# Recommender MLP on one core: transposes leave PSUM through VectorE, and the last group of tiles ends as three and one

**Profile.** How to read it: one execution, slowest core, us unless ns; L and a number is a source line. 1 busy time by engine, 2 the same in 40 slices (tenths; PEclk the granted TensorE clock), 3 DMA queues, 4 the chain that set the end, 5 groups by cost and what they waited for, 6 DMA issues and landing times.

```text
span 477.7 us, 9393 instructions
## 1 busy us (share of the span) xinstructions
PE 470.3 (98%) x2304; PEld 406.7 (85%) x2304; DVE 302.6 (63%) x354; ACT 103.3 (22%) x176; POOL 350.0 (73%) x375
## 2 busy tenths in 40 slices
PE   7999999999999999999999999999999999999997
PEld 4888888898888888988888899888888898888866
DVE  6887766667565666667456666677566575657520
ACT  4810222222010222122002222203002222124023
POOL 5777777777777777777777777777777777777770
PEclk9999999999999999999999999999999999999996
DMA  7973444444423335345223434343344444433330
GB/s 186 219 190 30 66 66 68 66 67 71 66 28 68 56 40 100 33 68 105 30 28 67 62 33 67 67 68 68 66 29 65 36 60 68 28 30 27 27 26 5
DMA packets 23264, 30.43 MB, mean 64 GB/s; under 512 B 10741, under 2 KB 12813, under 8 KB 23210
## 3 DMA queue, kind: packets, MB, share of 16 engines
q0 software_dynamic: 11840, 12.15, 29.7%
q1 hardware_dynamic: 9778, 17.30, 12.3%
q10 hardware_dynamic: 1592, 0.39, 0.4%
HBM read 29.79 MB, written 0.01 MB: 62 GB/s over the span
## 4 chain that ended last, share of the span: by engine, by line
PE 96%; DVE 2%; ACT 1%; DMA 1%; issue 0%; ACTq 0%; DVEq 0%
PE pick_ps L649 76%; PE h_ps L726 11%; PE xt_ps L705 5%; PE h_ps L649 2%; PE spread_ps L735 1%; PE spread_ps L643 1%; DVE mask L440 1%; DMA field_ids<-n_r_sparse_features_dram 1%; DVE low L431 0%; ACT relu_h L599 0%; ACT xt_ps L585 0%; DVE picked L452 0%; ACT high L574 0%; PE h_ps L717 0%; PE pick_ps L705 0%
## 5 line engine op out<-in xcount | busy, mean ns | idle before, releaser
L393 POOL DMA_INDIRECT x<-L_rec_sparse_tables_dram,field_rows x320 | 302.0, 944 | 97.7 <-issue 96.5
L649 PE MATMUL pick_ps<-high,mask 128*128 128x448 f32 x896 | 331.3, 371 | 1.2 <-DVE picked L452 0.7
L649 PE MATMUL pick_ps<-low,mask 128*128 128x448 f32 x896 | 327.5, 365 | 0.5 <-DVE low L431 0.4
L452 DVE TENSOR_TENSOR picked<-pick_ps,one_hot 128x448 f32<-128x448 f32 x128 | 120.4, 943 | 130.2 <-PE pick_ps L649 130.1
L649 PEld LDWEIGHTS pick_ps<-high,mask 128*128 128x128 f32 x896 | 168.3, 188 | 15.2 <-ACT high L574 1.3
L649 PEld LDWEIGHTS pick_ps<-low,mask 128*128 128x128 f32 x896 | 168.5, 188 | 13.6 <-DVE low L431 1.2
L593 ACT COPY xt<-xt_ps 128x512 f32<-128x512 f32 (+1 forms) x56 | 32.2, 576 | 293.0 <-PE xt_ps L705 165.1
L460 DVE TENSOR_REDUCE x_kept<-picked 128x64 f32<-128x896 f32 x66 | 71.5, 1085 | 2.2
L440 DVE TENSOR_TENSOR mask<-spread_ps,held 128x896 fp32r<-128x896 f32 x65 | 70.1, 1080 | 0.0
L726 PE MATMUL h_ps<-xt,w 128*128 128x512 f32 (+1 forms) x116 | 61.0, 609 | 0.0
L431 DVE TENSOR_TENSOR low<-xt_ps,high 128x448 fp32r<-128x448 f32 x65 | 40.1, 617 | 22.1 <-ACT xt_ps L585 22.1
(11 more groups left out here) (56 smaller groups left out, 82.6 us busy)
## 6 DMA issues: line engine op xcount, KB each, us to landing
x_kept<-L_rec_sparse_tables_dram SPq DMA_DIRECT2D x896, 0.2 KB
table<-L_rec_sparse_tables_dram SPq DMA_DIRECT2D x28, 448.0 KB
x_kept<-L_rec_sparse_tables_dram ACTq DMA_DIRECT2D x640, 0.2 KB
x<-L_rec_sparse_tables_dram,field_rows POOLq DMA_INDIRECT x320, 3.3
table<-L_rec_sparse_tables_dram SPq DMA_DIRECT2D x7, 392.0 KB
w<-in_L_rec_W_dram SPq DMA_DIRECT2D x1, 896.0 KB, 8.9
x_kept<-L_rec_sparse_tables_dram,field_rows POOLq DMA_INDIRECT x18, 3.4
x<-in_L_rec_user_emb_dram,pair_rows POOLq DMA_INDIRECT x16
```

What stands on the lines that cost most here:

```text
L393: nc.gpsimd.indirect_dma_start(out=to, out_offset=None, in_=source, in_offset=bass.IndirectOffsetOnAxis(ap=rows, axis=0), element_offset=o ...
L452: nc.vector.tensor_tensor(picked[n % 2][:, :, s].rearrange("p e s -> p s e"), banks_of(n)[k][:, :half].rearrange("p (s e) -> p s e", e=emb ...
L649: return nc.tensor.matmul(banks_of(n)[b][:, :half], mask[n % MASKS][:, k, :], part[i % PARTS][:, b * half:(b + 1) * half], start=(k == 0 a ...
```

**Old kernel.**

- median of 3 runs: 480.26 us (479.56 to 480.73)
- profiled execution, own time: 479.54 us
- its span: 477.7 us
- granted TensorE clock, mean: 0.991
- TensorE busy: 470.3 us, 98%
- VectorE busy: 302.6 us, 63%
- ScalarE busy: 103.3 us, 22%
- GpSimd busy: 350.0 us, 73%

**Reference program.**

```python
# 2048 rows; two id columns and 26 sparse columns, embeddings of 64 float32
ue = user_emb[user_ids]                     # 125000 x 64
ie = item_emb[item_ids]                     # 125000 x 64
se = [sparse_tables[f][ids[:, f]] for f in range(26)]   # 26 x 12500 x 64
concat = concatenate([ue, ie, *se], -1)     # 2048 x 1792
h = relu(concat @ W1 + b1)                  # 1792 x 128
y = sigmoid(h @ W2 + b2)                    # 2048 x 1
```

**Patch.** Thirteen tiles of field 21 are copied rather than twelve (SP 7.5, ScalarE 5.5), the scanned tiles of it are the last two, and 369 gathers remain. Jobs done beside the scan are moved out of PSUM by VectorE, those left for the end by ScalarE. The last quad ends in one job of three tiles and one of a single tile. The first seven table slices have buffers of their own (four before). The first loads are issued in another order and from other queues, the slices of the first table in fewer pieces, and VectorE makes `one_hot` after the last low part rather than in between.

```diff
-SP_COPIES = [(t, 0, P) for t in (4, 5, 8, 9, 12, 2, 3)]
-ACT_COPIES = [(t, 0, P) for t in (6, 7, 10, 11, 13)]
+SP_COPIES = [(t, 0, P) for t in (0, 1, 4, 5, 8, 9)] + [(12, 0, 64), (10, 0, P)]
+ACT_COPIES = [(t, 0, P) for t in (2, 3, 6, 7)] + [(12, 64, P), (11, 0, P)]
...
-    scan = [(a, t) for a in range(tables) for t in range(tiles if a < tables - 1 else LAST_TILES)]
+    scan = [(a, t) for a in range(tables) for t in range(0 if a < tables - 1 else tiles - LAST_TILES, tiles)]
...
+    last = tiles - TOGETHER
     parts = [(c, q * TOGETHER, TOGETHER) for c in range(chunks) for q in range(quads)]
-    last = parts.index((final, tiles - TOGETHER, TOGETHER))
-    parts[last:last + 1] = [(final, t, 1) for t in range(tiles - TOGETHER, tiles)]
+    parts = [part for part in parts if part[0] < single_chunk and part[:2] not in ((final - 1, last), (final, last))] + \
+        [(final - 1, last, TOGETHER), (final, last, TOGETHER - 1), (final, tiles - 1, 1)] + [part for part in parts if part[0] >= single_chunk]
...
+        later = x_kept[1][:].rearrange("p t e -> p (t e)")
+        early = [later[:, :cols], later[:, cols:2 * cols], x[1][:].rearrange("p t e -> p (t e)")[:, :cols]]
...
             if rows == REACH:
-                return [(0, SPREAD, REACH), (SPREAD, P, REACH)]
+                return [(0, P, REACH)]
...
         def _(sp):
             sp.dma_start(pair_ids[:, 0, :], user_ids.rearrange("(p t) -> p t", p=P)).then_inc(pair_loaded, DMA_INC)
-            sp.dma_start(numbers[:], scan_numbers).then_inc(numbers_loaded, DMA_INC)
-            sp.dma_start(eye[:], ident).then_inc(eye_loaded, DMA_INC)
...
             for i in range(tables * SLICES):
-                if i >= LOADS:
+                if i >= SLICES:
-                    sp.wait_ge(low_ready, 2 * (i - LOADS) + 2)
+                    sp.wait_ge(low_ready, 2 * before_in_home(i)[-1] + 2)
...
+            for i in range(LOADS, SLICES):
+                nc.gpsimd.memset(load_to(i)[P - 32:, :], 0.0).then_inc(tail_clear, 1)
             pool.wait_ge(pair_rows_ready, 1)
...
+            def move(j):
+                dve.wait_ge(turned, j + 1)
+                if j >= 2:
+                    dve.wait_ge(multiplied, j - 1)
+                nc.vector.tensor_copy(xt[j % 2][:], xt_ps[:]).then_inc(moved_beside, 1)
...
                     add_up(n - 1)
                     if n + 1 < len(scan):
                         masks(n + 1)
+                for j in after[n - 1]:
+                    move(j)
                 if n in split_at:
                     low_part(split_at[n], 0)
...
             select(len(scan) - 1, 1)
             add_up(len(scan) - 1)
+            for j in after[len(scan) - 1]:
+                move(j)
+            dve.wait_ge(multiplied, few + 1)
+            nc.vector.tensor_copy(sums, h_ps[last_quad][:, (TOGETHER - 1) * P:]).then_inc(sums_moved, 1)
...
         def _(act):
...
+            act.dma_start(eye[:], ident).then_inc(eye_loaded, DMA_INC)
+            act.dma_start(numbers[:], scan_numbers).then_inc(numbers_loaded, DMA_INC)
...
             for n in range(len(scan)):
-                for j in after[n - 1] if n > 0 else []:
-                    move(j)
...
             for j in left:
                 move(j)
-                for q in finish_behind[j]:
-                    if q == last_quad:
-                        act.wait_ge(multiplied, closes[q] + 1)
-                        nc.scalar.copy(sums, h_ps[q][:]).then_inc(sums_moved, 1)
-                    else:
-                        relu(closes[q], q * TOGETHER, TOGETHER)
-                if j in alone:
-                    relu(j, jobs[j][1], 1)
+                if j in finish_behind:
+                    q = finish_behind[j]
+                    relu(closes[q], q * TOGETHER, TOGETHER)
+                if j == few:
+                    act.wait_ge(sums_moved, 1)
+                if j in (few, alone):
+                    relu(j, *jobs[j][1:])
...
             for j in left:
-                if j not in alone:
+                if j < few:
                     turn(j)
                     multiply(j - 1)
...
+            multiply(few - 1)
+            if few - 2 in finish_behind:
+                head(finish_behind[few - 2] * TOGETHER, TOGETHER)
+            turn(few)
+            if few - 1 in finish_behind:
+                head(finish_behind[few - 1] * TOGETHER, TOGETHER)
+            multiply(few)
+            turn(alone)
+            carry_over()
+            multiply(alone)
+            head(*jobs[few][1:])
+            head(*jobs[alone][1:])
```

More of the change, by code:

```diff
@@ L81, in rec_mlp @@
     sparse_rows = sparse_tables.rearrange("f v e -> (f v) e")
-    scan = [(a, t) for a in range(tables) for t in range(tiles if a < tables - 1 else LAST_TILES)]
+    scan = [(a, t) for a in range(tables) for t in range(0 if a < tables - 1 else tiles - LAST_TILES, tiles)]
     scan_at = {(SCANS[a], t): n for n, (a, t) in enumerate(scan)}
     singles = [(SINGLE_FIELD, t) for _, t in BLOCKS]
-    assert [t for _, t in singles] == list(range(LAST_TILES, LAST_TILES + len(singles)))
+    assert [t for _, t in singles] == list(range(len(singles)))
     split_at = {(a - 1) * tiles + (4 + 2 * k if k < SLICES - 1 else tiles - 1): a * SLICES + k for a in range(1, tables) for k in range(SLICES)}
@@ L135, in single_behind @@
                 if of == t:
-                    behind = max(behind, 2 + beside * rows_of(copies[:n + 1]) // rows_of(copies))
+                    behind = max(behind, 4 + beside * rows_of(copies[:n + 1]) // rows_of(copies))
         return behind
@@ L155, in rec_mlp @@
             now += GROUP_US
-    ready.sort(key=lambda r: (r[2][2] == 1, r[1] == len(scan), r[0]))
+    ready.sort(key=lambda r: (r[2][2] < TOGETHER, r[2][2] == 1, r[1] == len(scan), r[0]))
     left = range(len(jobs), len(jobs) + len(ready))
     jobs += [r[2] for r in ready]
-    alone = [j for j, job in enumerate(jobs) if job[2] == 1]
     job_at = {(c, t): j for j, (c, first, count) in enumerate(jobs) for t in range(first, first + count)}
+    few, alone = left[-2], left[-1]
+    assert jobs[few] == (final, last, TOGETHER - 1) and jobs[alone] == (final, tiles - 1, 1)
     split_before = {j: SLICES + sum(m <= n for m in split_at) for n in range(len(scan)) for j in after[n]}
@@ L165, in rec_mlp @@
     opens = [min(js) for js in quad_jobs]
[L168 to L178, removed]
+    closes = [max(j for j in js if j < few) for js in quad_jobs]
+    last_quad = quads - 1
+    finish_behind = {}
+    for q in sorted(range(last_quad), key=lambda q: closes[q]):
+        finish_behind[next(j for j in left if j > closes[q] and j not in finish_behind)] = q
+    ends = closes[:last_quad] + [few, alone]
+    assert closes[last_quad] == few - 1 and max(finish_behind) < few
+    finished = [(finish_behind[j] * TOGETHER, TOGETHER) for j in sorted(finish_behind)] + [jobs[few][1:], jobs[alone][1:]]
     with ExitStack() as ctx:
@@ L215, in rec_mlp @@
         table = [sb(f"table{r}", [P, cols]) for r in range(LOADS)]
+        later = x_kept[1][:].rearrange("p t e -> p (t e)")
+        early = [later[:, :cols], later[:, cols:2 * cols], x[1][:].rearrange("p t e -> p (t e)")[:, :cols]]
+        assert len(early) == SLICES - LOADS
         high = [sb(f"high{r}", [P, cols], F32R) for r in range(PARTS)]
@@ L240, in rec_mlp @@
         tail_clear = sem("tail_clear")
-        table_loaded = [sem(f"table_loaded_{r}") for r in range(LOADS)]
+        table_loaded = [sem(f"table_loaded_{r}") for r in range(SLICES)]
         pair_rows_ready = sem("pair_rows_ready")
@@ L254, in rec_mlp @@
         gathered_kept = [[sem(f"gathered_kept_{c}_{q}") for q in range(quads)] for c in range(kept)]
-        gathered_last = [sem(f"gathered_last_{t}") for t in range(TOGETHER)]
+        gathered_last = [sem("gathered_few"), sem("gathered_alone")]
         turned = sem("turned")
-        moved = sem("moved")
+        moved_beside = sem("moved_beside")
+        moved_left = sem("moved_left")
         multiplied = sem("multiplied")
@@ L295, in table_rows, with home_of, load_to, before_in_home @@
             return bass.AP(sparse_tables.tensor, at, [[per_holder * emb, end - first], [1, rows * emb]])
+        def home_of(i):
+            return i if i < SLICES else i % LOADS
+        def load_to(i):
+            return table[home_of(i)][:] if home_of(i) < LOADS else early[home_of(i) - LOADS]
+        def before_in_home(i):
+            return [m for m in range(i) if home_of(m) == home_of(i)]
         def loaded(i):
-            return sum(len(load_parts(m)) for m in range(i % LOADS, i + 1, LOADS)) * DMA_INC
+            return sum(len(load_parts(m)) for m in before_in_home(i) + [i]) * DMA_INC
         def banks_of(n):
@@ L318, in turned_in, with moved @@
             return pick_ps[0] if j in left and (j - left[0]) % 2 else xt_ps
+        def moved(j):
+            return (moved_left, j - left[0] + 1) if j in left else (moved_beside, j + 1)
         def sum_of(j):
```

(139 more changed lines are left out.)

**After the run.** New time over old: 1.0301, so slower.

The changed kernel takes 494.41 us (493.60 to 494.96), against 480.5 us of the kernel before beside it: a ratio of 1.0301, with a 95% interval of 1.0282 to 1.0320. That is 13.9 us slower; 477.1 us had been forecast.

What follows compares the result with a forecast made beforehand. TensorE, busy for 98% of the span, was taken to bound the kernel. 4.3 us saved at the end, less 0.8 for the last move and 0.3 at the start, gave 3.2 us saved: 477.1 us, between 475.3 and 479.5.

Steps and rivals of the forecast that it cites:

- only saves one gather on GpSimd: Thirteenth copied tile: saves one gather on GpSimd, which the end does not wait for; no time given for it.
- the middle would not move: During the scan: TensorE is busy for 98% of the span and scanned tiles stay 66, so no change.
- gave 0.3 us: At the start: table transfers come about 0.9 us earlier, beside the load of `field_ids`; 0.3 us lost.
- shrink to 5.1: At the end: one three-tile and one single-tile round replace four single-tile rounds, 9.4 to about 5.1 us, 4.3 saved.
- the 0.8 us more that were forecast: Behind the last scanned tile: the move queues behind VectorE's select and add, so TensorE waits 0.8 us more than 0.72.
- 3.5 had been summed: At the end: 4.3 us saved by fewer rounds, less 0.8 us of added wait for the last move.
- fit in VectorE's idle time, as forecast: Beside the scan: about 52 moves add some 31 us to VectorE, against 130 us idle before the selects; no new wait.
- The rival that had been named: Late VectorE costs TensorE some 0.1 us at 52 jobs, start another 1 us: about 483 us; slower by over 0.3%: 0.06.

**Why the prediction was wrong.**

- **The main cause was missed: the extra copied tile.** The prediction said that this tile "only saves one gather on GpSimd" and that the middle would not move; it put the tile's cost at nothing. Half of that tile, 64 row copies, went to ScalarE's queue. At 29.66 us for 64 rows (measured in the changed kernel) that is 30 us more of issuing, on a queue whose idle gaps of over 1 us summed to 16.0 us through its copies before the change, and to 3.9 us after. ScalarE's splits of the table came late, and TensorE, whose transposes share a PSUM bank with the splits, waited 10.4 us in six places for the low parts. With five tiles on ScalarE instead of 5.5, and nothing else changed but SP's half tile more, the kernel took 482.74 us instead of 494.41, so 11.7 of the 13.9 us lost came back, and that wait fell to 1.5 us.
- **The busy share misled.** ScalarE stood at 22% before and its issuing isn't in that number, so an engine that was nearly full looked idle. The Trainium skill's page "DMA: Bandwidth & Descriptors", section "Issuing engines are not separate DMA queues", says that the issuing time is "usually small relative to the DMA itself". For one 256-byte row the traces agree: 0.46 us of ScalarE's queue (29.66 / 64), where a row copy on SP's queue, with eight tiles copied there, landed 1.80 us after its issue. It is the sum that this kernel ran into: 704 such rows fill some 326 us of the queue, as an estimate from that pace.
- **A slow wait cost more than its length.** After the longest wait, 3.34 us, TensorE's granted clock was 0.50 (1.2 GHz) for some 3 us. It is part of what came back with the copies.
- **The start was mis-sized.** The prediction named the right place, table traffic that starts earlier beside the small loads, and gave 0.3 us. Putting the loads of `numbers` and `eye` (the constants of the masks, and the identity matrix) ahead of the table again took 494.41 to 490.76 us, so 3.65 us. I had looked at `field_ids` alone (1.6 us later) and not at `numbers`, which moved from ahead of the traffic into it and landed 7.33 us after its issue. With the table held back until it was in, it took under 2.5 us from the same queue. The Trainium skill's page "DMA: Bandwidth & Descriptors" says in the same section, "Issuing engines are not separate DMA queues", that transfers of all issuing engines run on the same 16 DMA engines and interleave. The trace agrees: another queue was no shelter.
- **The end: the size came out, in part by luck.** The prediction had the 9.4 us from the last whole-quad multiply to the last head, read as four rounds that wait for one another, shrink to 5.1. With the two losses out of the way it measured 5.21 us. The last move behind VectorE's select and add made TensorE wait 1.6 us instead of 0.72, near the 0.8 us more that were forecast. So the whole stretch from the last scanned matmul on came out 3.4 us shorter, where 3.5 had been summed. But the reading of the 9.4 us missed the clock. In the kernel before, the granted clock was 0.50 from 470 us to the last head's end at 475.5, and TensorE was busy for 4.95 us of that. The same two matmuls of a single tile took 0.34 us just before the clock fell and 0.64 us after. So at 1.00 that work would take about half the time, and some 2.5 of the 4.2 us saved are the clock, as an estimate, and some 1.7 the fewer rounds. The new end does not always keep the clock: in the changed kernel itself it stood at 0.50 from 487 us on, and the same stretch took 6.2 us (483.47 to 489.64). Why it falls in one run and not in another is open.
- **The moves on VectorE are harmless, and of no use here.** They fit in VectorE's idle time, as forecast, apart from 1.4 us in the first job, which they reach late. But ScalarE gained next to nothing by giving them up: with start and copies restored the kernel takes 478.41 us with them on VectorE and 478.38 us on ScalarE (a difference under about 1 us may be hidden there); with the changed start and copies it is 494.41 and 493.23 us.

The rival that had been named, VectorE too late beside every job, is not what happened: with the moves back on ScalarE alone the kernel still took 493.23 us. The two losses undone one at a time give 11.7 and 3.65 us; undone together, with the thirteenth tile gathered again, 16.0 us (494.41 to 478.41). The 0.7 us over their sum lie within the spread of the runs; the 1.9 us that TensorE waited for SP's copies at the end when SP had eight tiles would be enough for them, but this was not isolated.

**What to carry to other kernels.**

Count the issuing time of a queue as work: an engine at 22% busy can be full, and the number to look at is the idle time between its issues, not its share. Before moving work off such a queue, measure what the work costs the queue; here 52 moves of 0.59 us took 4.7 us of its idle gaps, and 64 issues take 30 us. Keep small loads that open a chain ahead of bulk traffic in time, not only on another queue. And before a slow stretch is put down to its dependences, look at the clock in it: here about 2.5 of 9.4 us were half speed.

**What the runs showed of the hardware.**

TensorE's granted clock fell after some waits. The changed kernel around its longest wait, busy time of each engine by stretch, in the order PE, weight loads, DVE, ACT and POOL, then the granted clock, the DMA share and GB/s:

```profile
335.00:340.00 5.00, 2.04 (x9) 1.12 (x7) 1.68 (x3) 1.91 (x3) 3.78 (x5) 0.98 0.25 27
340.00:341.00 1.00, 0.62 (x3) 0.65 (x4) 1.00 (x2) 0.00 (x0) 0.71 (x1) 0.50 0.15 33
341.00:342.00 1.00, 1.00 (x5) 0.93 (x4) 0.96 (x2) 0.00 (x0) 0.95 (x1) 0.50 0.57 126
342.00:343.00 1.00, 1.00 (x4) 0.90 (x3) 1.00 (x2) 0.37 (x1) 0.74 (x1) 0.50 0.96 283
343.00:344.00 1.00, 1.00 (x5) 0.89 (x5) 0.79 (x2) 0.75 (x2) 0.70 (x2) 0.89 0.52 131
```

TensorE had been idle for 3.34 us; on its return it worked at 0.50 for nearly 3 us, so about 1.4 us were lost on top of the wait, as an estimate (half of the 2.7 us from 340.38 on). Other waits of the changed kernel, such as 2.54 us ahead of 123.1 us, show a clock of 1.00 behind them. At the end of the kernel before, the clock fell to 0.50 between 469 and 470 us and stayed there; TensorE's last pause of 0.5 us ahead of that had ended at 466.87 us. A row copy of 256 bytes took 0.46 us of ScalarE's queue, as 64 took 29.66.
